# Feed-forward rows without GpSimd, a new order of TensorE's steps, and weight splits in 512-column pieces, in a gated cross-attention layer

**Profile.** One profiled execution on the slowest core, in us unless ns is written; L12 is line 12 of the kernel. 1 busy time (PEld: TensorE's weight loads), 2 busy tenths in 40 slices (PEclk: granted clock), 3 DMA queues, 4 the chain that ended last, 5 costly groups with the idle time before them and its releaser, 6 DMA issues.

```text
span 130.2 us, 2358 instructions; the slowest of 8 cores (124.1 to 130.2 us)
## 1 busy us (share of the span) xinstructions
PE 106.7 (82%) x930; PEld 87.9 (67%) x930; DVE 56.9 (44%) x185; ACT 44.0 (34%) x87; POOL 39.1 (30%) x59
## 2 busy tenths in 40 slices
PE   6749989888889889973849999583959999988781
PEld 2138677766667557742638799582859999888671
DVE  3278143350505365297010064286056433964362
ACT  0302424725263834617260102156012221471500
POOL 7000280242915609604756000003021250024210
PEclk9999999999999999999555599999655799999999
DMA  2999982000000000000000000000000000020002
GB/s 59 232 274 308 330 275 57 6 3 0 5 0 0 0 5 3 5 0 3 0 0 5 0 0 0 0 0 0 5 0 0 0 0 0 8 81 0 0 0 81
DMA packets 5227, 5.67 MB, mean 44 GB/s; under 512 B 864, under 2 KB 4832, under 8 KB 5216
## 3 DMA queue, kind: packets, MB, share of 16 engines
q1 hardware_dynamic: 3984, 4.07, 10.3%
q10 hardware_dynamic: 1232, 1.45, 3.8%
HBM read 5.00 MB, written 0.52 MB: 42 GB/s over the span
## 4 chain that ended last, share of the span: by engine, by line
PE 68%; ACT 9%; issue 6%; DMA 5%; DVE 5%; POOL 2%; POOLq 1%; SPq 0%; ACTq 0%
PE psum L334 20%; PE psum L344 12%; PE psum L362 8%; PE psum L492 6%; PE psum L410 6%; PE psum L388 6%; DMA cin<-in_ctxT 5%; ACT scratch L577 5%; PE psum L393 3%; PE psum L473 2%; PE psum L500 2%; ACT scratch L620 2%; PE psum L418 1%; DVE scratch L808 1%; POOL scratch L887 1%
## 5 line engine op out<-in xcount | busy, mean ns | idle before, releaser
L899 POOL TENSOR_TENSOR h_lo<-scratch,h_hi 128x512 fp32r<-128x512 f32 x7 | 8.9, 1277 | 44.7 <-DVE h_hi L812 44.7
L887 POOL TENSOR_SCALAR_AFFINE_SELECT scratch<-scratch 128x256 f32<-128x256 f32 x32 | 12.0, 409 | 27.2 <-ACT scratch L577 27.2
L620 ACT ACTIVATE scratch<-psum,bi_sb 128x256 f32<-128x256 f32 x32 | 12.9, 475 | 18.0 <-PE psum L334 18.0
L731 DVE TENSOR_REDUCE maxima<-psum 128x2 f32<-128x256 f32 x16 | 6.7, 421 | 25.9 <-PE psum L393 25.9
L577 ACT ACTIVATE scratch<-psum 128x768 f32<-128x768 f32 x16 | 12.1, 809 | 7.4 <-PE psum L418 7.4
L362 PE MATMUL psum<-w_hi,h_hi 128*128 128x256 f32 x32 | 9.8, 307 | 4.7 <-issue 3.2
L388 PE MATMUL psum<-k,q 32*128 32x128 f32 (+1 forms) x128 | 11.2, 353 | 2.7 <-ACT scratch L577 2.0
L492 PE MATMUL psum<-scratch,v_ones 128*32 128x128 f32 (+1 forms) x128 | 8.2, 380 | 4.2 <-POOL scratch L887 2.3
L388 PEld LDWEIGHTS psum<-k,q 32*128 32x128 f32 x128 | 7.5, 184 | 6.0 <-ACT scratch L577 4.0
L334 PE MATMUL psum<-aT_hi,wb_hi 128*128 128x256 f32 x32 | 9.8, 308 | 2.0 <-DVE aT_lo L761 1.5
L732 DVE TENSOR_REDUCE maxima<-psum 128x2 f32<-128x512 f32 x16 | 10.9, 681 | 0.0
(11 more groups left out here) (110 smaller groups left out, 223.4 us busy)
## 6 DMA issues: line engine op xcount, KB each, us to landing
wi_in<-in_wiT SPq DMA_DIRECT2D x2, 512.0 KB, 13.4
w_in<-in_w2T SPq DMA_DIRECT2D x1, 1024.0 KB, 15.8
xin<-in_x SPq DMA_DIRECT2D x2, 256.0 KB, 6.5
cin<-in_ctxT SPq DMA_DIRECT2D x2, 256.0 KB, 8.2
wb_in<-in_bT ACTq DMA_DIRECT2D x1, 512.0 KB, 12.4
out<-x SPq DMA_DIRECT2D x4, 128.0 KB, 1.7
wk<-in_wkT ACTq DMA_DIRECT2D x1, 256.0 KB, 5.4
wq<-in_wqT ACTq DMA_DIRECT2D x1, 256.0 KB, 7.7
```

The costliest lines, as they stand in the source:

```text
L620: last = nc.scalar.activation(dst[:, j, :], ps_of(fill)[:, j * SEQ:(j + 1) * SEQ], ACT.Relu, bias=bi_sb[:, c:c + 1])
L887: p_.affine_select(out=blk, in_=blk, pattern=[[0, T], [1, P]], compare_op=ALU.is_ge, fill=0.0, base=0, channel_multiplier=-1).then_inc(mas ...
L899: p_.tensor_tensor(h_lo[:, slots_of(n), :], hidden[:, n % HSLOTS], h_hi[:, slots_of(n), :], ALU.subtract).then_inc(h_ready, 1)
```

**Old kernel.**

- time, median of 3 runs: 132.16 us (130.45 to 133.35)
- profiled execution, its time / span of its slowest core: 131.96 us / 130.2 us
- spans of the 8 cores: 124.1 to 130.2 us, granted clock 0.907 to 0.957
- TensorE busy: 106.7 us (82%), 930 matmuls
- VectorE, ScalarE, GpSimd busy: 56.9 us (44%), 44.0 us (34%), 39.1 us (30%)
- relus of ScalarE (L620), 128x256: 32, 475 ns each
- h_hi by VectorE (L812), 128x512: 8, 426 ns each
- chain that ended last: PE 68%, ACT 9%, issue 6%, DMA 5%, DVE 5%, POOL 2%

**Computes.**

```python
x = x + tanh(g_xattn) * xattn(layernorm(x), ctx, ctx, wq, wk, wv, wo)   # 16 heads of 16, causal
hs = layernorm(x)
scores = softmax(hs @ gate_w.T + gate_b); top_v, top_i = top_k(scores, 2)
out = 0
for e in range(8):
    gate = count(top_i == e) * top_v.sum(-1)
    inter = hs @ wi.T + bi + (hs @ lora_A[e].T) @ lora_B[e].T            # 256 -> 1024
    out = out + gate * (relu(inter) @ wo.T + bo)                         # 1024 -> 256
x = x + tanh(g_ffn) * out
```

**Patch.** TensorE's list is written out in another order, which keeps the same steps. The second relu is no longer made by ScalarE: VectorE takes max(psum, -bi) straight from PSUM and adds the first relu, ScalarE rounds that plus bi to h_hi, and VectorE makes h_lo, for all pairs, in pieces of 256 columns. down waits for each piece, and its loops over token tiles and chunks are exchanged. up2 no longer waits for its bank as a fill of its own, but for the first relu. GpSimd and ScalarE split wb, wi and w2 in pieces of 512 columns. The warm-up has 16 matmuls in place of 10, and the other engines' orders follow the new list.

```diff
@@ -48,49 +47,21 @@
...
-
-    fill_in = {
-        ("S", 0): [("v", 0, 1), ("k", 1)],
-        ("S", 1): [("xT", 1)],
-        ("S", 2): [("q", 1)],
...
-    def put(step):
-        out.append(step)
-        out.extend(fill_in.get(step, ()))
-
-    put(("S", 0))
-    for n in range(NG):
-        if n + 1 < NG:
-            put(("S", n + 1))
-        put(("mT", n))
-        if n > 0:
-            put(("AV", n - 1))
-        put(("ST", n))
-    put(("AV", NG - 1))
-    return out
...
 STEPS = [
-    ("k", 0), ("xT", 0), ("v", 0, 0), ("q", 0), *attention_steps(),
-    ("base", 0, 0), ("oT", 1, 0), ("oT", 1, 1), ("base", 0, 1), ("nT", 1), ("base", 0, 2), ("wo", 1), ("base", 0, 3),
-    ("aT", 0), ("up1", 0, 0), ("up1", 0, 1), ("up2", 0, 0), ("up1", 0, 2), ("up2", 0, 1), ("down", 0, 0),
-    ("x2T", 1), ("lga", 1), ("up1", 0, 3), ("up2", 0, 2), ("down", 0, 1), ("up2", 0, 3), ("base", 1, 0), ("down", 0, 2),
-    ("base", 1, 1), ("aT", 1), ("down", 0, 3), ("base", 1, 2),
-    ("up1", 1, 0), ("up1", 1, 1), ("up2", 1, 0), ("up1", 1, 2), ("up2", 1, 1), ("base", 1, 3), ("down", 1, 0), ("up1", 1, 3),
-    ("up2", 1, 2), ("down", 1, 1), ("up2", 1, 3), ("down", 1, 2), ("down", 1, 3),
+    ("k", 0), ("xT", 0), ("v", 0, 0), ("q", 0), ("v", 0, 1), ("S", 0), ("xT", 1), ("S", 1), ("mT", 0), ("ST", 0), ("k", 1),
+    ("S", 2), ("mT", 1), ("AV", 0), ("ST", 1), ("mT", 2), ("q", 1), ("S", 3), ("AV", 1), ("ST", 2), ("v", 1, 0), ("v", 1, 1),
+    ("S", 4), ("mT", 3), ("AV", 2), ("ST", 3), ("mT", 4), ("S", 5), ("AV", 3), ("ST", 4), ("oT", 0, 0), ("oT", 0, 1),
+    ("S", 6), ("mT", 5), ("nT", 0), ("AV", 4), ("ST", 5), ("wo", 0), ("S", 7), ("mT", 6), ("AV", 5), ("mT", 7), ("ST", 6),
+    ("ST", 7), ("x2T", 0), ("AV", 6), ("base", 0, 0), ("lga", 0), ("AV", 7), ("base", 0, 1), ("oT", 1, 0), ("oT", 1, 1),
+    ("base", 0, 2), ("nT", 1), ("aT", 0), ("wo", 1), ("up1", 0, 0), ("base", 0, 3), ("up1", 0, 1), ("up1", 0, 2),
+    ("up2", 0, 0), ("up2", 0, 1), ("up2", 0, 2), ("up1", 0, 3), ("x2T", 1), ("down", 0, 0), ("up2", 0, 3), ("lga", 1),
+    ("down", 0, 1), ("base", 1, 0), ("base", 1, 1), ("down", 0, 2), ("down", 0, 3), ("aT", 1), ("base", 1, 2),
+    ("base", 1, 3), ("up1", 1, 0), ("up1", 1, 1), ("up1", 1, 2), ("up2", 1, 0), ("up2", 1, 1), ("up1", 1, 3), ("up2", 1, 2),
+    ("up2", 1, 3), ("down", 1, 0), ("down", 1, 1), ("down", 1, 2), ("down", 1, 3),
 ]
...
-        relu1 = scratch[:, 0:1024].rearrange("p (s c t) -> p s c t", s=2, c=2)
-        relu2 = scratch[:, 1024:2048].rearrange("p (s c t) -> p s c t", s=2, c=2)
-        hidden = scratch[:, 2048:2048 + HSLOTS * 512].rearrange("p (s c t) -> p s c t", s=HSLOTS, c=2)
+        relu1 = scratch[:, 0:HSLOTS * 512].rearrange("p (s c t) -> p s c t", s=HSLOTS, c=2)
+        hidden = scratch[:, HSLOTS * 512:2 * HSLOTS * 512].rearrange("p (s c t) -> p s c t", s=HSLOTS, c=2)
...
         def wait_taken(eng, fill):
-            eng.wait_ge(taken_sem(fill), NUMBER[fill])
+            if fill[0] == "up2":
+                eng.wait_ge(hidden_ready, 2 * (PAIRS * fill[1] + fill[2] + 1))
+            else:
+                eng.wait_ge(taken_sem(fill), TAKING[fill])
...
-                pe.wait_ge(w2_split, 2)
-                if n == LAST_PAIR:
-                    pe.wait_ge(last_h_ready, 1)
-                else:
-                    pe.wait_ge(h_ready, n + 1)
+                pe.wait_ge(w2_split, 4)
                 if i == 0:
                     for k in range(banks):
                         wait_free(pe, ("result", b, k))
-                for t in range(T):
-                    dst = result(b, t)
-                    for j in range(2):
-                        slot, c = slots_of(n).start + j, 2 * i + j
+                for j in range(2):
+                    slot, c = slots_of(n).start + j, 2 * i + j
+                    pe.wait_ge(h_ready, c + 1 + CHUNKS * b)
+                    for t in range(T):
                         for k, (a, w) in enumerate(((h_hi, 0), (h_hi, 1), (h_lo, 0))):
-                            last = mm(dst, a[:, slot, t * P:(t + 1) * P], w2[w][:, c, :],
+                            last = mm(result(b, t), a[:, slot, t * P:(t + 1) * P], w2[w][:, c, :],
                                       start=(c == 0 and k == 0 and t < banks), stop=True, skip_group_check=True)
-                    if i == PAIRS - 1 and t + banks >= T:
-                        last.then_inc(full_sem(("result", b, t % banks)), 1)
+                        if c == CHUNKS - 1 and t + banks >= T:
+                            last.then_inc(full_sem(("result", b, t % banks)), 1)
                 if i < PAIRS - 1:
                     last.then_inc(down_done, 1)
...
-                    pe.wait_ge(wb_split, 1)
+                    pe.wait_ge(wb_split, 2)
                     wait_taken(pe, ("aT", b))
+                    if k == 1:
+                        wait_taken(pe, ("up1", b, s[2]))
                     for i in range(2):
                         last = products(ps[:, i * SEQ:(i + 1) * SEQ], cols(wb, (2 * s[2] + i) * P, P),
                                         cols((aT_hi, aT_lo), 0, SEQ, TOP * b + k), 1, False)
...
             def split_wi(i):
-                act.wait_ge(wi_loaded[i], 16)
-                copy(wi[0][:, i:i + 1, :], wi_in[:, i:i + 1, :]).then_inc(act_hi, 1)
+                n, half = divmod(i, 2)
+                act.wait_ge(wi_loaded[n], 16)
+                copy(wi[0][:, n, half * 512:(half + 1) * 512], wi_in[:, n, half * 512:(half + 1) * 512]).then_inc(wi_hi, 1)
...
-            def relu(kind, b, i):
-                fill, n = (kind, b, i), PAIRS * b + i
-                wait_full(act, fill)
-                if n == 0 and kind == "up1":
...
+            def relu(b, i):
+
+                fill, n = ("up1", b, i), PAIRS * b + i
+                if n == 0:
                     act.wait_ge(small_loaded, 16 * NSMALL)
                     wait_full(act, ("AV", NG - 1))
-                if n >= 2:
-                    act.wait_ge(hidden_ready, n - 1)
-                dst = (relu1 if kind == "up1" else relu2)[:, n % 2]
+                if n >= HSLOTS:
+                    wait_taken(act, ("up2", *divmod(n - HSLOTS, PAIRS)))
+                wait_full(act, fill)
                 for j in range(2):
                     c = 2 * i + j
-                    last = nc.scalar.activation(dst[:, j, :], ps_of(fill)[:, j * SEQ:(j + 1) * SEQ], ACT.Relu, bias=bi_sb[:, c:c + 1])
+                    last = nc.scalar.activation(relu1[:, n % HSLOTS, j, :], ps_of(fill)[:, j * SEQ:(j + 1) * SEQ], ACT.Relu,
+                                                bias=bi_sb[:, c:c + 1])
                 last.then_inc(taken_sem(fill), 1)
+
+            def h_high(b, i):
+
+                n = PAIRS * b + i
+                if n >= HSLOTS:
+                    wait_down(act, n - HSLOTS)
+                for j in range(2):
+                    c = 2 * i + j
+                    act.wait_ge(hidden_ready, CHUNKS * b + c + 1)
+                    nc.scalar.activation(h_hi[:, slots_of(n).start + j, :], hidden[:, n % HSLOTS, j, :], ACT.Identity,
+                                         bias=bi_sb[:, c:c + 1]).then_inc(h_hi_ready, 1)
...
-            router_exp(0)
             att_rows(1)
             aT_hi_rows(0)
-            relu("up1", 0, 0)
-            relu("up1", 0, 1)
-            relu("up2", 0, 0)
-            relu("up2", 0, 1)
-            relu("up1", 0, 2)
+            relu(0, 0)
+            relu(0, 1)
+            relu(0, 2)
+            h_high(0, 0)
+            relu(0, 3)
             x2T_hi_rows(1)
-            relu("up1", 0, 3)
-            relu("up2", 0, 2)
-            relu("up2", 0, 3)
+            h_high(0, 1)
+            h_high(0, 2)
+            h_high(0, 3)
+            router_exp(0)
             router_exp(1)
             aT_hi_rows(1)
-            relu("up1", 1, 0)
-            relu("up1", 1, 1)
-            relu("up2", 1, 0)
-            relu("up2", 1, 1)
-            relu("up1", 1, 2)
-            relu("up1", 1, 3)
-            relu("up2", 1, 2)
-            relu("up2", 1, 3)
+            relu(1, 0)
+            relu(1, 1)
+            relu(1, 2)
+            h_high(1, 0)
+            relu(1, 3)
+            h_high(1, 1)
+            h_high(1, 2)
+            h_high(1, 3)
...
             def hidden_rows(b, i):
+
+                fill, n = ("up2", b, i), PAIRS * b + i
+                wait_full(dve, fill)
+                if n >= HSLOTS:
+                    dve.wait_ge(h_ready, 2 * (n - HSLOTS + 1))
+                for j in range(2):
+                    c = 2 * i + j
+                    last = v.scalar_tensor_tensor(out=hidden[:, n % HSLOTS, j, :], in0=ps_of(fill)[:, j * SEQ:(j + 1) * SEQ],
+                                                  scalar=minus_bi[:, c:c + 1], in1=relu1[:, n % HSLOTS, j, :], op0=ALU.max,
+                                                  op1=ALU.add)
+                    last.then_inc(hidden_ready, 1)
+
+            def biases():
+                dve.wait_ge(small_loaded, 16 * NSMALL)
```

(259 more changed lines are left out.)

1 line of the change is left out of this document (removed).

**Estimate beforehand.** TensorE was taken to bound the kernel, busy 106.7 of 130.2 us, with its idle time and half clock to be won. 132.2 - 7 (waits) + 1.5 (new waiting) - 2.5 (clock) = 124.2 us, range 118.5 to 130 us.

**Effect.** Change in run time: -16.7%.

| | before | after |
|---|---|---|
| time, median | 131.73 us | 109.35 us (108.35 to 109.98, 4 runs) |
| ratio, 95% interval | | 0.833 (0.820 to 0.846) |
| slowest core's span | 130.2 us | 106.6 us |
| TensorE busy / not busy in that span | 106.7 / 23.5 us | 98.4 / 8.2 us |
| granted clock, 8 cores | 0.907 to 0.957 | 0.968 to 1.0 |

The change took 22.4 us off (131.73 to 109.35 us), almost three times the 8.0 us of the forecast. In the slowest core's span TensorE is idle for 15.3 us less and busy for 8.3 us less, though it has 6 matmuls more; the two add up to the 23.6 us between the spans.

The account below looks back on a forecast made before the run.

Parts of the forecast that it names:

- The waits to be won: TensorE's waits for x2T's low part, the mask and at down: 3.4 + 3.2 + 2.3 + 1.5 = 10.4 us, 7 expected back.
- The new wait that was feared: First batch's down: its first hidden rows sit behind the second batch's layer norm on VectorE, about 1.5 us of new waiting.
- The clock: Two dips to half clock after TensorE's pauses: about 2.5 us back in all, since part of the waiting stays.
- The feed-forward rows: Chain from last relu to down: 2.6 us before, first 256-column piece now after about 1.4 us; part of the 7 us.
- VectorE's extra work: 4.5 us more on VectorE could pause TensorE half a microsecond at eight downs, bringing dips: 136 us; chance of slower 0.06.
- The attention order: Attention stages: only the wait for the mask, 2.3 us, was counted, met by putting x2T and one base ahead.

**Why the prediction was wrong.**

The direction was right, and so was the mechanism of the order: TensorE's list now has other work in the places where it waited. The size was wrong by a factor of almost three: 8.0 us off was forecast (132.2 to 124.2 us), and 22.4 us came off (131.73 to 109.35 us). Two terms of the sum were too small, the waits and the clock.

**Main cause of the outcome.** The new order of the steps, TensorE's list with the other engines' orders that follow it. With the order new and only the old feed-forward rows put back, the kernel took 116.2 us beside 132.6 us for the kernel before, 15 to 16.4 us less; with the new rows alone it took 130.4 us. The order pays twice: TensorE's waits outside the start went from 17.0 to 8.1 us with it (and to 2.7 us with the new rows as well), and most of the half clock that followed the pauses went too.

**The waits to be won (forecast: 7 of 10.4 us, less 1.5 us of new ones).** This step failed: it counted four groups of waits and expected a third of them to stay. Those four (for x2T's low part, for the mask, and two for h at down) went down to 0.2 us. Seven smaller groups, 6.6 us together, were left out of the sum; with whatever is new they went down to 2.5 us. Among them were five waits of 0.4 us on average for ScalarE's exponentials before new scores steps, and 1.5 us for aT's low part. In all, 14.3 us of waits went where 5.5 us were forecast.

**The new wait that was feared (forecast: 1.5 us).** It was that the first down waits for rows which stand behind the second batch's layer norm on VectorE. This was no new wait: the kernel before had it (2.4 us, inside the waits at down), and with the old order and the new rows it was 1.8 us. With the new order it is gone, as more steps stand between the first up2 and that down.

**The clock (forecast: 2.5 us).** This step failed too. With the old kernel unchanged but for matmuls of zeros in five of its waits, the granted clock rose from 0.91 to 0.96 up to 0.97 to 1.0, that is from stretches at 1.2 GHz to 2.4 GHz nearly throughout, and the time fell from 132.6 to 124.2 us, by 7 to 8.4 us. The prediction priced one dip, from the busy time in a window of 10 us (60 to 70 us), and then took that price for both. But the first dip goes on to about 75 us, with TensorE busy without a break from 70 us on, and the second is about as dear; the kernel before, windows over both:

```profile
60.00:75.00 15.00, 10.89 (x82) 8.53 (x83) 2.01 (x5) 5.09 (x9) 7.82 (x10) 0.56 0.01 2
92.00:104.00 12.00, 10.50 (x57) 10.12 (x56) 5.14 (x21) 2.28 (x5) 1.75 (x2) 0.57 0.00 1
```

The second number behind the stretch is TensorE's busy time, and 0.56 and 0.57 are the clock. By the prediction's own reckoning (busy time times the missing share of the clock) that is an estimate of 4.8 + 4.5 = 9.3 us, near the measured 7 to 8.4 us. The Trainium skill, "TensorE: Matmul & The Clock Gate", section "What's actually happening", says that "the default state is throttled, and activity releases the throttle"; the run with the zeros agrees: it added nothing but activity and gained 7 to 8.4 us.

**The feed-forward rows (forecast: a chain shorter by 1.2 us, part of the 7 us).** Right in kind, and dependent on the order. In the old order the rows are worth some 2 us, within the spread of the runs. In the new order they are worth 6.8 us (116.2 to 109.4 us), and the waits say where: with the old rows in the new order TensorE waited 2.8 us for x2T's low part and 2.4 us for h at the downs, and with the new rows neither on the slowest core. The old rows held VectorE up: with the pairs close together its cast to h_hi took 1.37 us beside GpSimd's h_lo and 0.43 us alone, and GpSimd's h_lo 1.64 us in place of 1.28 us. The Trainium skill, "SBUF — State Buffer", section "SBUF: two separate sides", describes a port pair shared by VectorE and GpSimd as an exclusive lock, not a bandwidth split; these durations agree with one engine waiting for the other. How much of the 6.8 us is this and how much the shorter chain was not separated.

**VectorE's extra work (the feared way to a slower end).** The new pieces are as long as forecast (16 + 16 pieces of 0.476 and 0.475 us), and they delayed TensorE at no down. VectorE was busy for 59.1 us of 106.6, only 2.2 us more than before and not 4.5: the prediction set 32 full durations against old busy times, but pieces in a row overlap, and 16 pieces of 0.476 us count for 6.8 us of busy time.

**The attention order.** The prediction gave the attention stages nothing but the mask's 2.3 us. With the old order up to the last transposed scores and all else new, the kernel took 119.5 us, 10.1 us more. Kept busy with matmuls of zeros in its two longest waits it took 116.1 us: about 3 us of the 10 were clock, and the other 7 us or so go with the waits that are still there.

**Weight pieces and warm-up.** No part of the gain: with pieces of 1024 columns and 10 warm-up matmuls the changed kernel took 110.3 us, a ratio of 0.831 to the kernel before against 0.833.

**What to carry to other kernels.**

Before forecasting a new order for a bounding engine, add up all its waits outside the start, the half-microsecond ones too, and price the clock on its own: look for every dip in the granted clock, and count the busy time under it, not the pause ahead of it. To learn what the clock costs, put matmuls of zeros into waits that exist anyway, in banks that are about to be filled; it takes ten lines, and here it priced the clock at 7 to 8.4 us of the old kernel's 132.6 us. New rows on the other engines were worth little (2 us) while the bounding engine's list asked for their result too early, and much more (6.8 us) once the list ran ahead.

**What the runs showed of the hardware.**

Filling five waits with 34 matmuls of zeros moved the clock of the slowest core from 0.907 to 0.972, though it did no useful work. In the kernel before, pauses of 1.5 to 2.4 us a few microseconds apart were followed by 1.2 GHz for 10 to 14 us on the slowest core. Shorter pauses did it too, but not on every core: in the changed kernel all cores waited for 1.0 and 0.8 us in the same stretch (51 to 55 us, TensorE busy for 2.2 us of 4 on core 7 and 2.3 us on core 0), and from 55 to 61 us the clock was 0.50 on core 7 and 1.00 on core 0. Five of the eight cores stayed at 2.4 GHz from start to end, with TensorE busy for 91% of core 0's span and all eight cores at work.
